# First attention: ScalarE copies an even pair's scores out of their banks first and does the preceding odd pair's exponential second

## The chip, the cores and the metric

One core of a Trainium2 chip runs the whole kernel, in one launch. The metric is the device time of a launch in microseconds (us). The core's engines run side by side, each through its own list of instructions in order, and wait for one another by semaphores: PE (TensorE, matmuls), ACT (ScalarE), DVE (VectorE), POOL (GpSimd) and SP (SyncE, which starts most transfers).

## What is computed

The kernel computes two layers, each x + s * silu(f): s is an attention over the normalised rows, f a mixture of experts on the same rows. The change lies in the attention of the first layer: 16 batch entries of 256 rows and 128 columns, 16 heads of 8 columns, with a bias that depends on the distance of the two rows.

```python
def proj(W, b):
    y = x @ W.T + b
    return y.reshape(B, S, N_HEADS, D_K).transpose(0, 2, 1, 3)
Q, K, V = (proj(Wq, bq), proj(Wk, bk), proj(Wv, bv))
scores = jnp.einsum('bhqd,bhkd->bhqk', Q, K) / math.sqrt(D_K)
scores = scores + _rel_bias_matrix(rel_bias, S)[None]
attn = jax.nn.softmax(scores, axis=-1)
out = jnp.einsum('bhqk,bhkd->bhqd', attn, V)
out = out.transpose(0, 2, 1, 3).reshape(B, S, D_MODEL)
return out @ Wo.T + bo
```

Behind it come the experts of the first layer, the second layer's dense and routed experts, a second attention of another form, and the last sums.

## The kernel before

Each engine's list of work is written out by hand as a Python block that issues instructions in order; semaphores (the dictionary `a`, names such as "B" or "PV") tie the lists together. A later instruction of an engine never overtakes an earlier one that waits.

The first attention goes through 16 items, one per batch entry b. In each there are eight pairs of heads, t = 0 to 7, and for each pair the scores are computed twice. One set, in row form, is for item b + 1 and serves only to find each row's maximum (`max_scores`, lines 691 and 697 on PE, `reduce_maxima`, line 1500 on DVE). The other, transposed, is for item b and goes on to the exponentials (`exp_scores`, line 722, four matmuls into `wide[2]`, two PSUM banks that all pairs share). The maxima reach the second set as one more row of its operands: PE turns them (line 710), ACT copies them (`copy_maxima`, line 1068) and SP moves them into place.

Since all pairs share `wide[2]`, it must be emptied before the next pair's scores may be written. For even t ACT does this (`take_scores`, line 1084, "Sa"), and POOL adds the bias afterwards in SBUF (`add_bias_pool`, line 571, "Sp"). For odd t DVE takes the scores out and adds the bias in one instruction (`add_bias`, line 1509, "Sv"). Then ACT does the exponentials in place (`exponentials`, line 1091, "E"). `exp_scores` of an odd pair waits for "Sa", of an even pair for "Sv". The copies are in a ring of eight buffers, one per pair.

When two pairs' exponentials are there, PE multiplies them with the values (`weigh_values`, line 736, four groups of 16 matmuls per item; the last column of the values is one and gives the denominators). Its first wait is

```python
def weigh_values(b, u, gr):
    pe.wait_ge(a["E"], b * NPAIR + (2 * gr + 2))
```

ACT copies each group's result out (`copy_group`, line 1074), PE turns the four (`transpose_outputs`, line 747), DVE divides (`normalise_outputs`, lines 1518 and 1520), PE turns back (line 756), ACT adds the values' bias (line 1078), and PE applies the output weights (line 763).

On PE an item is written as: for each t, `exp_scores(b, t)`, then `max_scores(b + 1, t)`, and behind these at t = 1 the group 3 of the values of item b - 1, at t = 3 `transpose_outputs(b - 1)` and group 0 of item b, at t = 5 group 1, at t = 7 group 2. In the first four items DVE also does the routing of the experts between its pieces, and from the fifth on POOL scatters rows to the experts between its bias additions. The last item has no maxima to compute ahead.

ACT's list for one item is the function `attend_act`; the order of its lines is the order of ACT's work. The order of the exponentials is 7 and 6 of the item before, then 1, 0, 3, 2, 5, 4.

Of the kernel before, what the change touches and what calls it, by code (L numbers as in the profile page):

```python
# [126 lines left out]
def build(nc, x, wpack, vectors, shb, relb, wcat0, wcat1, out):  # L127
# [10 lines left out]
    with ctx:  # L138
# [850 lines left out]
        def _(act):  # L989
# [68 lines left out]
            def fetch_values(n, u):  # L1058
                if not isinstance(n, int) or n >= 2:
                    act.wait_ge(a["PV"], n * 4 - 4)  # L1060
                src = vall[:, 2 * n:2 * n + 2, :] if isinstance(n, int) else vall[:, bass.ds(n * 2, 2), :]
                A(vaug[u][:, :, :, 0:DK], src.rearrange("p k (h d) -> p k h d", d=DK), ACT.Copy).then_inc(a["v_sb"], 1)

            def copy_maxima(n, g):
                act.wait_ge(a["mT"], n * 2 + (g + 1))
                if not isinstance(n, int) or n:
                    act.wait_ge(a[f"M{g}"], n * 32)
                A(nmaxT[g][0:H0 // 2, :], PX.bitcast(bf16)[0:H0 // 2, 0:S], ACT.Copy).then_inc(a["nmT"], 1)

            def copy_group(b, gr, first=False):  # L1070
                act.wait_ge(a["PV"], b * 4 + (gr + 1))
                if not first:
                    act.wait_ge(a["To"], b + 1)
                A(oT[:, gr, :], PO[:, 0:S], ACT.Copy).then_inc(a["oTs"], 1)

            def add_value_bias(b):
                act.wait_ge(a["Tn"], b + 1)
                A(onT, PX[:, 0:2 * P], ACT.Identity, bias=bv_c).then_inc(a["onT"], 1)

            def take_scores(b, t):  # L1080
                act.wait_ge(a["B"], b * NPAIR + (t + 1))
                if not isinstance(b, int) or b:
                    act.wait_ge(a["PV"], b * 4 + (t // 2 - 3))
                A(scores[t], wide[2][:, :], ACT.Copy).then_inc(a["Sa"], 1)  # L1084

            def exponentials(b, t):
                if t % 2:
                    act.wait_ge(a["Sv"], b * (NPAIR // 2) + (t // 2 + 1))
                else:
                    act.wait_ge(a["Sp"], b * (NPAIR // 2) + (t // 2 + 1))  # L1090
                A(scores[t], scores[t], ACT.Exp).then_inc(a["E"], 1)  # L1091

            def attend_act(b, u, back=2, ahead=True):
                if back:
                    exponentials(b - 1, 7)
                take_scores(b, 0)
                if back:
                    copy_group(b - 1, 2, back < 2)
                    exponentials(b - 1, 6)
                copy_maxima(b, 1)  # L1100
                exponentials(b, 1)
                take_scores(b, 2)
                if back:
                    copy_group(b - 1, 3, back < 2)
                exponentials(b, 0)
                if ahead:
                    fetch_values(b + 1, 1 - u)
                exponentials(b, 3)
                take_scores(b, 4)
                copy_group(b, 0, not back)  # L1110
                exponentials(b, 2)
                if ahead:
                    copy_maxima(b + 1, 0)
                exponentials(b, 5)
                take_scores(b, 6)
                copy_group(b, 1, not back)
                exponentials(b, 4)
                if back:
                    add_value_bias(b - 1)
# [4 lines left out]
            fetch_values(0, 0)  # L1124
            copy_maxima(0, 0)
            attend_act(0, 0, back=0)
            attend_act(1, 1, back=1)
            with act.Fori(0, NB // 2 - 2) as it:
                attend_act(it * 2 + 2, 0)
                attend_act(it * 2 + 3, 1)  # L1130
# [53 lines left out]
            for j in range(NDJ):  # L1184
                gelus(moe[1], j, j % NWB, 16)
                if j in TURN:
                    b = TURN[j]
# [666 lines left out]
```

## Time and profile before

| | us |
|---|---|
| median of 3 runs | 948.71 (943.68 to 951.04) |
| the profiled execution | 951.69 |
| its span, first to last instruction | 949.6 |
| PE busy in the span | 768.1 (81%) |
| DVE, ACT, POOL busy | 570.5, 492.6, 448.1 |
| mean granted TensorE clock | 0.868 |

The profile is of one execution. A row of the timeline gives an instruction's start in us from the span's start, how long it took, its line, what it writes and reads, and in brackets how long its engine idled before it and what ended that. Similar instructions that follow one another are one row with their count. Lengths include a tail that the engine's next instruction overlaps, so that the distance from start to start is the better measure of what an instruction takes in a chain. A row of the windows gives a stretch and its length, the busy time (and count of instructions) of PE, its weight loads, DVE, ACT and POOL in it, the granted clock of TensorE (1.00 is 2.4 GHz) the share of the transfer engines that were busy, and GB/s.

### The profile page before, as it was taken

How to read it: one execution, taken by the hardware profiler on the slowest of the kernel's cores; microseconds unless marked ns; L12 is line 12 of the kernel's file. 1: busy time of each engine (PE TensorE's matmuls, PEld its weight loads, DVE VectorE, ACT ScalarE, POOL GpSimd, SP SyncE). 2: the span in 40 equal slices, each digit the busy share in tenths (PEclk: the TensorE clock that was granted, in tenths of full speed). 3: DMA queues.
4: the chain of work that ended last, by engine and by line, in shares of the span. 5: the costliest groups of instructions: out<-in, count | busy, mean ns of one | idle time of the engine just before them, and what ended most of it. 6: DMA issues, size and time to landing. Idle time of an engine off the chain costs nothing.

```text
span 949.6 us, 17751 instructions
## 1 busy us (share of the span) xinstructions
PE 768.1 (81%) x5562; PEld 521.4 (55%) x5562; DVE 570.5 (60%) x1300; ACT 492.6 (52%) x959; POOL 448.1 (47%) x394
## 2 busy tenths in 40 slices
PE   1746878889999999997699989959992895999950
PEld 0533123324333333333599978849982874899950
DVE  6646888878777777772143437673626796343325
ACT  0534355457777766775444434747770163555531
POOL 7800345258777877773055544430002764355540
PEclk9978788779888988886699999979995987999985
DMA  6587542102121221107477787760000113687737
GB/s 200 175 214 223 192 147 91 35 20 73 53 66 57 61 65 52 59 28 258 132 235 231 221 256 228 213 202 7 2 1 14 54 47 109 199 232 234 224 123 192
DMA packets 119152, 124.09 MB, mean 131 GB/s; under 512 B 11312, under 2 KB 100064, under 8 KB 119104
## 3 DMA queue, kind: packets, MB, share of 16 engines
q1 hardware_dynamic: 110976, 106.71, 38.4%
q0 software_dynamic: 8128, 16.78, 5.0%
q8 instruction: 25, 0.41, 0.2%
q14 instruction: 23, 0.19, 0.1%
HBM read 82.50 MB, written 40.81 MB: 130 GB/s over the span
## 4 chain that ended last, share of the span: by engine, by line
PE 62%; DVE 13%; issue 6%; POOL 5%; DMA 5%; ACT 5%; SPq 4%; ACTq 0%; POOLq 0%; DVEq 0%
PE wide L816 15%; PE wide L827 15%; PE wide L736 6%; PE wide L691 6%; POOL xg_dram L563 5%; PE wide L722 4%; PE wide L747 4%; PE wide L697 3%; ACT work L1084 2%; SPq L371 2%; DVE work L1500 2%; PE wide L881 2%; DMA stk_dram<-yy 1%; PE wide L890 1%; DVE yy L1509 1%
## 5 line engine op out<-in xcount | busy, mean ns | idle before, releaser
L607 POOL DMA_INDIRECT yg_dram<-work x138 | 134.6, 975 | 176.2 <-DVE work L1598 153.8
L1147 ACT ACTIVATE work<-wide,work 128x256 f32<-128x256 f32 x324 | 133.2, 472 | 137.0 <-PE wide L816 135.9
L1500 DVE TENSOR_REDUCE work<-wide 128x4 bf16<-128x1024 f32 x128 | 156.6, 1227 | 62.0 <-PE wide L697 61.6
L827 PE MATMUL wide<-work 128*128 128x128 f32 x1296 | 159.4, 277 | 0.0
L827 PEld LDWEIGHTS wide<-work 128*128 128x128 f32 x1296 | 153.8, 194 | 0.6
L816 PE MATMUL wide<-xT,work 128*128 128x256 f32 x552 | 137.6, 394 | 8.1 <-DMA work<-in_wcat 4.7
L571 POOL TENSOR_TENSOR work<-work,biasT 128x1024 f32<-128x1024 f32 x32 | 75.9, 2372 | 98.9 <-ACT work L1084 98.4
L816 PEld LDWEIGHTS wide<-xT,work 128*128 128x128 f32 x552 | 103.7, 198 | 22.5 <-DMA work<-in_wcat 6.5
L571 POOL TENSOR_TENSOR yy<-yy,biasT 128x1024 f32<-128x1024 f32 x32 | 75.5, 2361 | 60.1 <-ACT yy L1084 60.0
L691 PE MATMUL wide<-biasA,turnb 128*128 128x512 bf16 x256 | 91.5, 445 | 6.6 <-DVE wide L1491 5.6
L1091 ACT ACTIVATE yy<-yy 128x1024 f32<-128x1024 f32 x64 | 67.5, 1057 | 42.8 <-DVE yy L1509 42.8
L722 PE MATMUL wide<-work 49*128 49x256 bf16 x512 | 57.8, 310 | 33.8 <-DVE yy L1509 15.0
L1583 DVE COPY xT<-wide 128x256 f32<-128x256 f32 x69 | 29.2, 424 | 88.4 <-PE wide L838 88.3
L1091 ACT ACTIVATE work<-work 128x1024 f32<-128x1024 f32 x64 | 67.6, 1056 | 17.5 <-DVE work L1509 17.5
L563 POOL DMA_INDIRECT xg_dram<-bufB,sloti x64 | 63.0, 984 | 13.5 <-issue 12.8
L722 PEld LDWEIGHTS wide<-work 49*128 49x128 bf16 x512 | 15.4, 98 | 81.7 <-issue 29.8
L1595 DVE TENSOR_TENSOR work<-wide,work 128x256 f32<-128x256 f32 x69 | 29.2, 424 | 48.8 <-PE wide L827 48.7
L563 POOL DMA_INDIRECT xg_dram<-bufC,sloti x52 | 50.6, 973 | 15.8 <-issue 15.2
L697 PE MATMUL wide<-work 48*128 48x256 bf16 x512 | 55.6, 300 | 0.0
L697 PEld LDWEIGHTS wide<-work 48*128 48x128 bf16 x512 | 15.1, 97 | 67.7 <-issue 67.7
L1084 ACT ACTIVATE yy<-wide 128x1024 f32<-128x1024 f32 x32 | 32.6, 1019 | 37.0 <-PE wide L722 36.7
L559 POOL TENSOR_SCALAR bufC<-tokf 128x32 f32<-128x32 f32 x2 | 0.7, 326 | 99.7 <-DVE widx L1466 97.5
(277 smaller groups left out, 1310.3 us busy)
## 6 DMA issues: line engine op xcount, KB each, us to landing
work<-in_wcat SPq DMA_DIRECT2D x73, 578.0 KB
work<-stk_dram SPq DMA_DIRECT2D x128, 96.0 KB
xg_dram<-empty SPq DMA_DIRECT2D x35, 260.0 KB, 3.2
work<-xg_dram SPq DMA_DIRECT2D x69, 130.0 KB
yy<-yg_dram SPq DMA_DIRECT2D x14, 512.0 KB, 6.6
stk_dram<-yy SPq DMA_DIRECT2D x32, 192.0 KB, 2.1
stk_dram<-yy SPq DMA_DIRECT2D x32, 128.0 KB, 2.1
biasT<-ext_dram SPq DMA_DIRECT2D x1, 3072.0 KB, 12.2
```

The costliest lines, as they stand in the source:

```text
L563: g.indirect_dma_start(out=xg_dram[l], out_offset=bass.IndirectOffsetOnAxis(ap=sloti[k][:, t:t + 1].bitcast(u32), axis=0), in_=xn_sb[l][:, ...
L571: g.tensor_tensor(sc, sc, bass.AP(tensor=bt.tensor, offset=bt.offset + S - 1, ap=[list(bt.ap)[0], [BW, 2], [P, 2], [-1, S]]), ALU.add).the ...
L607: g.indirect_dma_start(out=yg_dram[l], out_offset=bass.IndirectOffsetOnAxis(ap=yid[v][:, s_:s_ + 1].bitcast(u32), axis=0), in_=yb[u][:, s_ ...
L691: mm(PA[t % 2][:, e * 2 * S:(e + 1) * 2 * S], turnb[:, :], bass.AP(tensor=b_.tensor, offset=b_.offset, ap=[list(b_.ap)[0], [P, 2], [1, S]] ...
L697: last = mm(PA[t % 2][:, (2 * e + c) * S:(2 * e + c + 1) * S], qst[u][pair_rows(e, TROWS), t, qt * P:(qt + 1) * P], kst[u][pair_rows(e, TR ...
L722: last = mm(PB[:, (2 * e + k) * S:(2 * e + k + 1) * S], kst[u][pair_rows(e), t, k * P:(k + 1) * P], qst[u][pair_rows(e), t, :], start=True ...
L736: last = mm(PO[32 * i:32 * i + DK + 1, 0:S], vaug[u][:, k, 4 * gr + i, :], sc[:, at:at + S], start=(k == 0), stop=(k == 1))
L816: last = mm(HP[u][c // 2][:, (c % 2) * TS:(c % 2 + 1) * TS], wb[v][:, c * P:(c + 1) * P], rows, start=True, stop=True)
L827: last = mm(YP[u][:, s_ * D:(s_ + 1) * D], hb[u][:, c, s_ * P:(s_ + 1) * P], wb[v][:, HID + c * D:HID + (c + 1) * D], start=(c == 0), stop ...
L1091: A(scores[t], scores[t], ACT.Exp).then_inc(a["E"], 1)
L1147: A(hb[u][:, c, :], bank[2 + 2 * u + c // 2][:, (c % 2) * TS:(c % 2 + 1) * TS], ACT.Gelu, bias=wb[v][:, bc:bc + 1]).then_inc(m["gelu"], 1)
L1500: V.tensor_reduce(nmax[:, :, 2 * t:2 * t + 2].rearrange("p c e -> p e c"), wide[t % 2][:, :].rearrange("p (e c k) -> p e c k", e=2, c=2), ...
```

## The change

In ACT's list for an item, each of the four copies of an even pair's scores (`take_scores`) now stands ahead of the exponential of the odd pair that precedes it in time (`exponentials` of 7, 1, 3 and 5), instead of behind it. The order of the copies among themselves and of the exponentials among themselves is the same; no instruction is added or taken out, and the lists of the other engines are as they were.

```diff
@@ -1091,28 +1091,27 @@
                 A(scores[t], scores[t], ACT.Exp).then_inc(a["E"], 1)
 
             def attend_act(b, u, back=2, ahead=True):
+                take_scores(b, 0)
                 if back:
                     exponentials(b - 1, 7)
-                take_scores(b, 0)
-                if back:
                     copy_group(b - 1, 2, back < 2)
                     exponentials(b - 1, 6)
                 copy_maxima(b, 1)
+                take_scores(b, 2)
                 exponentials(b, 1)
-                take_scores(b, 2)
                 if back:
                     copy_group(b - 1, 3, back < 2)
                 exponentials(b, 0)
                 if ahead:
                     fetch_values(b + 1, 1 - u)
+                take_scores(b, 4)
                 exponentials(b, 3)
-                take_scores(b, 4)
                 copy_group(b, 0, not back)
                 exponentials(b, 2)
                 if ahead:
                     copy_maxima(b + 1, 0)
+                take_scores(b, 6)
                 exponentials(b, 5)
-                take_scores(b, 6)
                 copy_group(b, 1, not back)
                 exponentials(b, 4)
                 if back:
```

On ACT at the start of item b = 1: the row of line 1084 copies pair 0's scores of this item, the moved row of line 1091 (waiting for "Sv") is the exponential of pair 7 of item 0.

```order
-L1091 ACTIVATE yy<-yy 128x1024 [waits attend0_Sv]
 L1084 ACTIVATE work<-wide2 128x1024 [waits attend0_PV,attend0_B]
+L1091 ACTIVATE yy<-yy 128x1024 [waits attend0_Sv]
 L1074 ACTIVATE work<-wide3 128x256 [waits attend0_PV]
 L1091 ACTIVATE yy<-yy 128x1024 [waits attend0_Sp]
 L1068 ACTIVATE work<-wide3 8x256 [waits attend0_M1,attend0_mT]
-L1091 ACTIVATE work<-work 128x1024 [waits attend0_Sv]
 L1084 ACTIVATE work<-wide2 128x1024 [waits attend0_PV,attend0_B]
+L1091 ACTIVATE work<-work 128x1024 [waits attend0_Sv]
```

The exponential of the odd pair 7 moved behind the copy of pair 0, so that it now stands directly ahead of the group's copy (1074) and of the exponential of pair 6 (waiting for "Sp").

On ACT further on in the same item: from the values' fetch (1062) on, the copies of the pairs 4 and 6 (1084) and the exponentials of the pairs 3, 2, 5 and 4 (1091).

```order
 L1062 ACTIVATE work<-yy 128x32x8 [waits attend0_PV]
-L1091 ACTIVATE work<-work 128x1024 [waits attend0_Sv]
-L1084 ACTIVATE yy<-wide2 128x1024 [waits attend0_PV,attend0_B]
+L1084 ACTIVATE yy<-wide2 128x1024 [waits attend0_PV,attend0_B]
+L1091 ACTIVATE work<-work 128x1024 [waits attend0_Sv]
 L1074 ACTIVATE work<-wide3 128x256 [waits attend0_To,attend0_PV]
 L1091 ACTIVATE work<-work 128x1024 [waits attend0_Sp]
 L1068 ACTIVATE work<-wide3 8x256 [waits attend0_M0,attend0_mT]
-L1091 ACTIVATE yy<-yy 128x1024 [waits attend0_Sv]
-L1084 ACTIVATE yy<-wide2 128x1024 [waits attend0_PV,attend0_B]
+L1084 ACTIVATE yy<-wide2 128x1024 [waits attend0_PV,attend0_B]
+L1091 ACTIVATE yy<-yy 128x1024 [waits attend0_Sv]
```

The copies moved ahead of the exponentials of the odd pairs 3 and 5; behind them follow, as before, a group's copy and the exponential of the even pair.

## Rows read from the trace of the kernel before

**Rows 1.** Windows, one per item b = 5 to 14: length, busy time by engine, PEclk, DMA
```profile
224.47:242.61 18.14, 17.02 (x176) 6.92 (x172) 15.12 (x16) 14.16 (x21) 15.36 (x11) 1.00 0.22 67
...
403.32:423.79 20.47, 19.83 (x170) 7.70 (x171) 15.09 (x16) 14.26 (x21) 15.35 (x11) 0.83 0.11 34
sum 199.32, PE 191.27 PEld 73.93 DVE 150.68 ACT 142.10 POOL 154.23; mean PE 19.13 PEld 7.39 DVE 15.07 ACT 14.21 POOL 15.42
```

**Rows 2.** Timeline of PE over item b = 5: start, length, instruction, idle before
```profile
227.70 1.05 PE L736 MATMUL wide<-yy,work 128*9 128x256 f32 x16
228.69 0.39 PE L722 MATMUL wide<-work 49*128 49x256 bf16 x4
...
230.62 0.39 PE L722 MATMUL wide<-work 49*128 49x256 bf16 x4 [0.68 <-ACT work L1084]
...
231.81 1.98 PE L747 MATMUL wide<-ident,work 128*128 128x36 f32 x16
233.71 1.05 PE L736 MATMUL wide<-work 128*9 128x256 f32 x16
234.69 0.39 PE L722 MATMUL wide<-work 49*128 49x256 bf16 x4
...
237.50 1.05 PE L736 MATMUL wide<-work 128*9 128x256 f32 x16
238.49 0.39 PE L722 MATMUL wide<-work 49*128 49x256 bf16 x4
...
240.41 0.39 PE L722 MATMUL wide<-work 49*128 49x256 bf16 x4 [0.30 <-ACT yy L1084]
...
241.62 1.05 PE L736 MATMUL wide<-yy,work 128*9 128x256 f32 x16
```

**Rows 3.** Timeline of ACT over the same item
```profile
228.60 1.06 ACT L1091 ACTIVATE work<-work 128x1024 f32<-128x1024 f32 x1 [0.34 <-DVE work L1509]
229.56 1.00 ACT L1084 ACTIVATE work<-wide 128x1024 f32<-128x1024 f32 x1
...
232.40 1.06 ACT L1091 ACTIVATE work<-work 128x1024 f32<-128x1024 f32 x1 [0.31 <-DVE work L1509]
235.21 1.02 ACT L1084 ACTIVATE yy<-wide 128x1024 f32<-128x1024 f32 x1 [1.75 <-PE wide L722]
236.13 0.38 ACT L1074 ACTIVATE work<-wide 128x256 f32<-128x256 f32 x1
236.39 1.06 ACT L1091 ACTIVATE work<-work 128x1024 f32<-128x1024 f32 x1
...
240.51 1.06 ACT L1091 ACTIVATE yy<-yy 128x1024 f32<-128x1024 f32 x1
```

**Rows 4.** Timelines of PE and ACT at the start of the last item, b = 15
```profile
426.92 1.05 PE L736 MATMUL wide<-yy,work 128*9 128x256 f32 x16 [0.62 <-ACT yy L1091]
...
424.64 1.01 ACT L1084 ACTIVATE work<-wide 128x1024 f32<-128x1024 f32 x1
...
425.81 1.06 ACT L1091 ACTIVATE yy<-yy 128x1024 f32<-128x1024 f32 x1
```

**Rows 5.** Timeline of PE in item b = 7
```profile
269.21 0.39 PE L722 MATMUL wide<-work 49*128 49x256 bf16 x4 [0.65 <-ACT work L1084]
...
270.39 2.33 PE L747 MATMUL wide<-ident,work 128*128 128x36 f32 x16
...
278.81 1.05 PE L736 MATMUL wide<-work 128*9 128x256 f32 x16
```

**Rows 6.** Windows of one microsecond, one of them in item b = 7
```profile
272.00:273.00 1.00, 1.00 (x8) 0.71 (x11) 0.33 (x2) 0.05 (x1) 0.76 (x1) 0.50 0.63 183
```

**Rows 7.** Timeline of PE where item b = 4 starts
```profile
204.06 0.61 PE L722 MATMUL wide<-work 49*128 49x256 bf16 x4 [4.26 <-DVE yy L1509]
```

## The prediction

> **What bounds the kernel now.** I read the cores and the page first (one core, span 949.6 us), then the windows item by item in the first attention, then the timelines of PE and ScalarE (ACT) over one item, then the stretches that differ. An item is one batch entry b, and is cut at its e0; e0 to e7 are its groups of scores for the exponentials (L722, one per head pair t), T0, T2, T4, T6 ScalarE's copies of the even pairs (L1084), x0 to x7 the exponentials (L1091), w0 to w3 the groups of values (L736). w_g waits for the exponentials of pairs 2g and 2g+1.
>
> Ten items, b = 5 to 14, run without routing work between them: 199.32 us together, 18.14 us for the first, at full clock, with PE busy 17.02, and 20.47 for the last, at a mean granted clock of 0.83 [rows 1]. Two of the ten are like the first, seven like the last, one lies between. So PE bounds this stage, with VectorE at 15.1 and ACT at 14.2 of 18.1 us. In the fast item PE waits for ACT twice: 0.68 us ahead of e3, which needs the bank that T2 empties, and 0.30 ahead of e7, which needs T6 [rows 2]. Those waits the change addresses: ACT began T2 at 229.56, straight behind x1, which ran from 228.60 [rows 3], while e2 had begun at 228.69 [rows 2].
>
> What decides is elsewhere in the same rows. x2 began at 236.39 and w1 at 237.50, 1.11 later; x4 began at 240.51 and w2 at 241.62, 1.11 later [rows 2, 3]. In the last item, where PE has less to do, the same 1.11 from x6 (425.81) to w3 (426.92) ends an idle PE's wait of 0.62 us for ACT [rows 4]. So 1.11 is what an exponential takes until its values' group can go, and in the fast item w1 and w2 have no slack: they start as PE gets there and as ACT gets done. The odd exponential costs nothing now because it runs while ACT would wait for PE: x3 ran from 232.40, and T4 still waited 1.75 us for e4 [rows 3].
>
> **The change part by part.** No instruction is added or removed; four exponentials per item, x7 of the item before and x1, x3, x5, move from ahead of a copy to behind it. ACT works in order, so each then stands between the copy and the even exponential that the next w needs. A copy waits for its e, its e waits (on PE, in order) for the w before, and that w waits for the even exponential. That closes a ring in each quarter of an item, of durations that the rows give: w to e 0.99 (237.50 to 238.49), e to T 0.52 (234.69 to 235.21), T to the next on ACT 0.92 (235.21 to 236.13), an odd exponential 0.96 (228.60 to 229.56), the copy of a group 0.26 (236.13 to 236.39), 1.11 to the next w: 4.76 us [rows 2, 3].
>
> From an even e to the next w this is 0.52 + 0.92 + 0.96 + 0.26 + 1.11 = 3.77. Set against what these stretches take in the fast item [rows 2]:
> e0 to w3: 3.23 now, 3.77 then, +0.54.
> e4 to w1: 2.81 now, 3.77 then, +0.96.
> e6 to w2: 3.13 now, 3.77 then, +0.64.
> e2 to w0: 5.02 now. Here PE has its own long path, for L747 with its 1.90 us stands ahead of w0: e2 to T2 0.52, T2 to e3 1.06, e3 to L747 1.19, some 0.05 because the copy of group 3 is later, 1.90: 4.72, a gain of 0.30.
> Sum: +1.84, an item at full clock of 19.98 us instead of 18.14. PE would wait some 0.5, 1.0 and 0.6 us ahead of w3, w1 and w2, and 0.4 instead of 0.68 ahead of e3.
>
> What else moves. POOL adds the bias between the copy of an even pair and its exponential; from T4 to x4 there are 5.3 us now (235.21 to 240.51 [rows 3]) and 4.76 + 0.92 + 0.96 + 0.26 = 6.9 then, so this stays hidden, and with 15.36 us of work per item [rows 1] POOL has room in 20. VectorE's bias addition, on which the odd exponentials wait, is now done earlier than they are asked for. The copies of the maxima, which SP's transfers wait for, stay behind the same even exponentials and shift with PE; so do their users e0 and e4.
>
> The sum over the stage:
> Ten items at full clock: 10 x 19.98 = 199.8 against 199.32, +0.5. The clock had cost the kernel before what the ring costs now.
> Slow stretches of the clock, not shown for the new order. In the slow items the granted clock falls to 0.50, the lower level (1.2 of 2.4 GHz), while L747 runs or just behind it [rows 6]; ahead of it stands the wait for T2, 0.65 us in this item, and L747 to w1 takes 8.42 us (270.39 to 278.81) [rows 5] against 5.69 (231.81 to 237.50) [rows 2]. In the new order this stretch takes 1.90 + 4.76 = 6.66 at full clock, so that a slow stretch costs 1.8, not 2.7. Bounds: none in ten, 0; one in each, +18. The wait ahead of e3 shrinks by some 40%, while L747 stays; I take three in ten, +5.4.
> Items 0 to 4. VectorE's routing work holds PE up in them (4.26 us at 204.06 [rows 7]), and much of the rest is at the lower clock, where PE covers the ring. I take two items' worth (the fast parts of b = 1 and b = 4), 2 x 1.84 = +3.7; bounds 0 and 5 x 1.84 = 9.2.
> The last item. PE has no maxima to compute ahead there and waits for ACT already [rows 4]: each of four quarters grows by the 0.96 of the odd exponential, less 0.3 because T0 (424.64 [rows 4], 0.85 behind e0, with which the tenth item of rows 1 ends at 423.79) no longer stands behind x7: +3.5. Nothing hides this, since the experts' loads wait for the last item's result.
> Together +13.1 us. The profiled execution took 951.69 us (span 949.6 and 2.1 around it), so 964.8; it stands 3.0 above the median of 948.71, which I put down to the varying count of slow stretches and carry over: 961.8, say 962.
>
> One rule of the skill speaks against the change. The Trainium skill, "TensorE: Matmul & The Clock Gate", section "A second HAM failure mode: psum-queue depth-cycling", says that a PE which idles briefly but often between groups of matmuls makes its clock swing between the two levels. The new order has more such short waits (2.5 us per item against 1.0); by that rule every item would have its slow stretch, the first rival below. The trace agrees in part: most of the ten items had one with two short waits [rows 5, 6], the first had the same waits and none [rows 1, 2].
>
> **The rivals.**
> *A slow stretch in every item.* +0.5 + 18 + 3.7 + 3.5 = +25.7, 977 on the profiled execution, 974 on the median. For it: eight of ten items have one now, and the waits grow. Against it: the fall came at L747 behind the wait ahead of e3 [rows 5, 6], and just that wait shrinks.
> *No slow stretch at all.* +7.7: 959 or, on the median, 956, which is within 1%. For it: the two items at full clock, with 0.68 us ahead of e3. Against it: the new waits.
> *The copies win: faster.* If the odd exponential found cover behind the copy, as it has ahead of it now, e3 and e7 would lose their waits of 0.68 and 0.30, 11 items x 0.98 = 10.8 us, and some of the slow stretches would go with the wait ahead of e3 (2.3 us each, half of eight: 9). That gives 929 to 938. The place is w1: it decides whether x2 can start 0.96 later without w1 noticing. The rows show 1.11 from x2 to w1 and no slack, so this needs PE to come to w1 about 1 us later by itself, which it does at the lower clock alone (8.42 against 5.69).
> *The order hardly matters.* If most of the stage ran at the lower clock, PE would cover ring and waits alike: within 5 us of before. Against it: each slow item still has half its length at full clock.
>
> **How the numbers follow.** Forecast, a handful of slow stretches: 0.48. Slow in every item: 0.20. None: 0.20. Hardly matters: 0.05. Faster: 0.07. A measurement tells about 1% (9.5 us) from no change. The forecast and the slow rival lie above 958.2: 0.68 slower. None and hardly matters: 0.25. Faster 0.07. The range leaves out the faster rival and the outer part of "hardly matters" and of the slow one: 953 to 974.
>
> **What would show it right or wrong.** Right: at full clock an item takes 20.0 us; PE idles ahead of w1 and w2, released by the exponentials; the wait ahead of e7 is gone and that ahead of e3 shorter; ACT goes copy, odd exponential, group copy, even exponential without a gap, then waits for PE. Wrong: fast items at 18 us or less, x2 done long before PE reaches w1; or items near 22 us, with the clock at its lower level in each, which would mean that the clock's share is mis-sized; or the difference outside this stage.

## The result, and the profile after

The changed kernel takes 968.53 us, median of ten runs (966.65 to 970.0); the kernel before 948.87, median of ten (943.68 to 953.81). The ratio is 1.0202, its interval 1.0181 to 1.0224, clear of 1: slower, by 19.7 us. The forecast was 962.0, its range 953 to 974.

First the groups by line, which tell where engines wait. Columns: line, engine, operation, tiles, count, busy us and mean ns, then the idle time just ahead of these instructions and what ended it. Of the kernel before, the values' groups on PE and the exponentials and copies on ACT:

```profile
L1091 ACT ACTIVATE work<-work 128x1024 f32<-128x1024 f32 x64 | 67.6, 1056 | 17.5 <-DVE work L1509 17.5
L1091 ACT ACTIVATE yy<-yy 128x1024 f32<-128x1024 f32 x64 | 67.5, 1057 | 42.8 <-DVE yy L1509 42.8
L736 PE MATMUL wide<-work 128*9 128x256 f32 x512 | 44.1, 474 | 0.6 <-ACT work L1091 0.6
L736 PE MATMUL wide<-yy,work 128*9 128x256 f32 x512 | 37.6, 412 | 2.5 <-ACT yy L1091 2.5
L1084 ACT ACTIVATE yy<-wide 128x1024 f32<-128x1024 f32 x32 | 32.6, 1019 | 37.0 <-PE wide L722 36.7
L1084 ACT ACTIVATE work<-wide 128x1024 f32<-128x1024 f32 x32 | 32.3, 1010 | 6.9 <-PE wide L722 6.9
```

The same groups of the changed kernel:

```profile
L1091 ACT ACTIVATE work<-work 128x1024 f32<-128x1024 f32 x64 | 67.3, 1053 | 0.0
L1091 ACT ACTIVATE yy<-yy 128x1024 f32<-128x1024 f32 x64 | 67.2, 1052 | 0.0
L736 PE MATMUL wide<-yy,work 128*9 128x256 f32 x512 | 39.6, 430 | 20.3 <-ACT yy L1091 20.3
L736 PE MATMUL wide<-work 128*9 128x256 f32 x512 | 38.1, 421 | 13.7 <-ACT work L1091 13.7
L1084 ACT ACTIVATE yy<-wide 128x1024 f32<-128x1024 f32 x32 | 32.8, 1024 | 77.1 <-PE wide L722 77.1
L1084 ACT ACTIVATE work<-wide 128x1024 f32<-128x1024 f32 x32 | 32.8, 1024 | 57.6 <-PE wide L722 57.6
```

ACT's busy times are as they were. Its idle time has moved: none is left ahead of an exponential (60.3 us before), 134.7 stand ahead of the copies (43.9 before), where ACT waits for PE's scores. And PE now waits 34.0 us for exponentials ahead of the values' groups, against 3.1. That is the trade in one view: the copy goes early, and the exponential that PE needs next goes late.

The windows of the items b = 5 to 14, to be read against [rows 1]: the second item, one of the two with a stretch at the lower clock, and the sum of the ten.

```profile
255.96:275.95 19.99, 17.23 (x174) 6.89 (x171) 15.09 (x16) 13.92 (x20) 15.31 (x11) 1.00 0.19 58
...
335.75:356.94 21.19, 18.68 (x174) 7.15 (x170) 15.08 (x16) 13.92 (x20) 15.38 (x11) 0.92 0.18 54
...
sum 201.62, PE 175.10 PEld 69.48 DVE 150.83 ACT 139.19 POOL 153.28; mean PE 17.51 PEld 6.95 DVE 15.08 ACT 13.92 POOL 15.33
```

A full-clock item takes 19.9 to 20.0 us (the last of the ten 19.6), 18.14 before. Eight of the ten are at full clock, two fall to a mean of 0.92; before, two were at full clock. PE is busy 175.1 us in the ten, 191.3 before, and still they take 2.3 us more. Where PE is busy 17.5 of 20.2 us and no other engine over 15.4, no engine is the bound of the stage, but a ring of waits.

The timeline of PE over the item of the first of these rows, b = 6, against [rows 2], from e0 to the next e0:

```profile
255.96 0.39 PE L722 MATMUL wide<-work 49*128 49x256 bf16 x4
...
259.80 1.05 PE L736 MATMUL wide<-yy,work 128*9 128x256 f32 x16 [0.47 <-ACT yy L1091]
260.78 0.39 PE L722 MATMUL wide<-work 49*128 49x256 bf16 x4
...
262.38 0.39 PE L722 MATMUL wide<-work 49*128 49x256 bf16 x4 [0.34 <-ACT work L1084]
...
263.67 1.97 PE L747 MATMUL wide<-ident,work 128*128 128x36 f32 x16
265.57 1.05 PE L736 MATMUL wide<-work 128*9 128x256 f32 x16
266.55 0.39 PE L722 MATMUL wide<-work 49*128 49x256 bf16 x4
...
270.31 1.05 PE L736 MATMUL wide<-work 128*9 128x256 f32 x16 [0.91 <-ACT work L1091]
271.29 0.39 PE L722 MATMUL wide<-work 49*128 49x256 bf16 x4
...
274.97 1.05 PE L736 MATMUL wide<-yy,work 128*9 128x256 f32 x16 [0.86 <-ACT yy L1091]
275.95 0.39 PE L722 MATMUL wide<-work 49*128 49x256 bf16 x4
```

The third quarter of the same item on ACT, against [rows 3]: T4, x3, the copy of group 0, x2, the copy of the maxima, T6.

```profile
267.07 1.02 ACT L1084 ACTIVATE yy<-wide 128x1024 f32<-128x1024 f32 x1 [2.28 <-PE wide L722]
267.99 1.05 ACT L1091 ACTIVATE work<-work 128x1024 f32<-128x1024 f32 x1
268.93 0.38 ACT L1074 ACTIVATE work<-wide 128x256 f32<-128x256 f32 x1
269.20 1.06 ACT L1091 ACTIVATE work<-work 128x1024 f32<-128x1024 f32 x1
270.14 0.36 ACT L1068 ACTIVATE work<-wide 8x256 bf16<-8x256 bf16 x1
271.73 1.02 ACT L1084 ACTIVATE yy<-wide 128x1024 f32<-128x1024 f32 x1 [1.23 <-PE wide L722]
```

From 267.07 to 270.31 one can walk the ring, the closed chain of waits through the two engines: the copy (0.92 to the next start), the odd exponential (0.94), the group's copy (0.27), the even exponential at 269.20, and w1 at 270.31, 1.11 later. ACT then stands still from 270.50 to 271.73, because e6 waits on PE behind w1. Stretch by stretch the item takes e0 to w3 3.84 (3.77 forecast), e2 to w0 4.79 (4.72), e4 to w1 3.76 (3.77), e6 to w2 3.68 (3.77).

### The profile page after: what moved, and what is told of

It is laid out like the page before. It is cut to its first block, busy times and chain, and to the rows that moved or that the text cites. A ratio compares the mean times of both kernels' runs of the same rounds, so it can differ in the third digit from the quotient of the medians.

```text
span 969.3 us, 17751 instructions
## 1 busy us (share of the span) xinstructions
PE 754.9 (78%) x5562; PEld 517.4 (53%) x5562; DVE 575.0 (59%) x1300; ACT 488.4 (50%) x959; POOL 448.0 (46%) x394
## 4 chain that ended last, share of the span: by engine, by line
PE 53%; DVE 13%; ACT 10%; issue 10%; POOL 5%; DMA 5%; SPq 4%; ACTq 0%; POOLq 0%; DVEq 0%
PE wide L816 15%; PE wide L827 15%; PE wide L736 7%; POOL xg_dram L563 5%; ACT yy L1091 4%; PE wide L722 3%; PE wide L747 3%; PE wide L691 2%; SPq L371 2%; DVE work L1499 2%; ACT work L1091 2%; PE wide L881 2%; ACT work L1074 1%; DMA stk_dram<-yy 1%; PE wide L697 1%
## 5 line engine op out<-in xcount | busy, mean ns | idle before, releaser
L691 PE MATMUL wide<-biasA,turnb 128*128 128x512 bf16 x256 | 86.6, 423 | 6.8 <-DVE wide L1490 5.9
L1084 ACT ACTIVATE work<-wide 128x1024 f32<-128x1024 f32 x32 | 32.8, 1024 | 57.6 <-PE wide L722 57.6
L736 PE MATMUL wide<-yy,work 128*9 128x256 f32 x512 | 39.6, 430 | 20.3 <-ACT yy L1091 20.3
```

What stands on the lines that cost most here:

```text
L691: mm(PA[t % 2][:, e * 2 * S:(e + 1) * 2 * S], turnb[:, :], bass.AP(tensor=b_.tensor, offset=b_.offset, ap=[list(b_.ap)[0], [P, 2], [1, S]] ...
L736: last = mm(PO[32 * i:32 * i + DK + 1, 0:S], vaug[u][:, k, 4 * gr + i, :], sc[:, at:at + S], start=(k == 0), stop=(k == 1))
```

## The experiments

The theory: the ring sets a full-clock item, each stretch from an even e to the next w taking the larger of the ring's 3.77 us and PE's own work there; and the clock's slow stretches give part of the loss back. Rivals: each early copy has a price of its own, whatever the others do; or the loss is the clock's, or lies outside the ten items.

All kernels below are the kernel before with ACT's order made a choice per pair (`early` names the pairs whose copy goes first), and the first edit is

```diff
+            def copy_and_exponential(b, t, early, back=True):
+                if t in early:
+                    take_scores(b, t)
+                if t:
+                    exponentials(b, t - 1)
+                elif back:
+                    exponentials(b - 1, 7)
+                if t not in early:
+                    take_scores(b, t)
...
-            def attend_act(b, u, back=2, ahead=True):
+            def attend_act(b, u, back=2, ahead=True, early=(4,)):
...
-                exponentials(b, 3)
-                take_scores(b, 4)
+                copy_and_exponential(b, 4, early)
```

with the same replacement at the pairs 0, 2 and 6. Times are medians beside runs of the kernel before on the same chip: of ten runs, of four for the pair 2, the pairs 4 and 6, the new order from item 4 on and pair 2 from item 4 on, and of a single run for the two repeats. Ratios stand with their interval. A low-clock item is one of the ten with a mean granted clock under 0.95; such counts are of one trace of each kernel.

### One pair at a time

**Pair 4 alone** (the edit above).

> Only the copy of pair 4 goes ahead of the exponential of pair 3; the other three stay as before. Ring theory: the loss is made where the odd exponential gets between a copy and the even exponential that the next values' group waits for, so here e4 to w1 takes 3.77 instead of 2.81 us and an item at full clock 18.14 + 0.96 = 19.1 us, with PE idle about 0.95 us ahead of w1, released by ACT; time some 5 to 15 us above the kernel before, by how many items keep a slow stretch. Clock theory: the order matters only through the slow stretches of the clock; items at full clock stay at 18.1 us and only their number changes.

953.83 us, ratio 1.002 (0.999 to 1.0051). PE of a full-clock item, from the group e4 on:

```profile
239.21 0.39 PE L722 MATMUL wide<-work 49*128 49x256 bf16 x4
...
242.96 1.05 PE L736 MATMUL wide<-work 128*9 128x256 f32 x16 [0.90 <-ACT work L1091]
243.94 0.39 PE L722 MATMUL wide<-work 49*128 49x256 bf16 x4
...
245.50 0.39 PE L722 MATMUL wide<-work 49*128 49x256 bf16 x4
...
246.69 1.05 PE L736 MATMUL wide<-yy,work 128*9 128x256 f32 x16
```

e4 to w1 is 3.75, as the ring has it. But e7 (245.50) no longer waits, and e6 to w2 (243.94 to 246.69) takes 2.75 instead of 3.13: w1's lateness gave ACT the time to be done with T6. The item takes 18.68, +0.54, where the stretch by itself gives +0.94.

**Pair 2 alone, pair 0 alone, pair 6 alone** (each against the kernel of pair 4)**:**

```diff
-            def attend_act(b, u, back=2, ahead=True, early=(4,)):
+            def attend_act(b, u, back=2, ahead=True, early=(2,)):
```

(and `(0,)`, `(6,)`).

> Only the copy of pair 2 goes ahead of the exponential of pair 1. Ring theory: here PE has 1.90 us of L747 ahead of w0, which covers the odd exponential, so e2 to w0 takes 4.72 instead of 5.02 us, an item at full clock 17.8 us, and PE idles ahead of e3 some 0.37 instead of 0.68 us; time 1 to 9 us below the kernel before, more if slow stretches go with the shorter wait. Rival, each copy put first costs its share (a quarter of 1.84): an item at full clock 18.6 us and the time 4 to 6 us above.

> Only the copy of pair 0 goes ahead of the exponential of pair 7 of the item before. Ring theory: e0 to w3 takes 3.77 instead of 3.23 us, an item at full clock 18.7 us, PE idles about 0.5 us ahead of w3; time 2 to 9 us above the kernel before. Clock theory: full-clock items stay at 18.1 us.

> Only the copy of pair 6 goes ahead of the exponential of pair 5. Ring theory: the wait of 0.30 us ahead of e7 goes, but e6 to w2 takes 3.77 instead of 3.13 us, an item at full clock 18.8 us, PE idles about 0.9 us ahead of w2; time 3 to 10 us above the kernel before. Clock theory: full-clock items get shorter by the 0.30 us of the wait ahead of e7, to 17.8 us.

Pair 2: 939.61 us, 0.988 (0.9828 to 0.9933), faster than the kernel before by its interval, though by less than 2%; full-clock items 17.90 to 18.0. Pair 0: 941.84 us, 0.9919 (0.9881 to 0.9956); items 18.31 to 18.40. Pair 6: 946.39 us, 0.9981 (0.9948 to 1.0015); items 18.67. The waits are where the table of stretches puts them: with pair 2 the one ahead of e3 shrinks from 0.68 to 0.34; with pair 0 a wait ahead of w3 comes; with pair 6 one ahead of w2. Pair 0's w3 and, 2.6 us on, its e3, in a full-clock item:

```profile
231.88 1.05 PE L736 MATMUL wide<-yy,work 128*9 128x256 f32 x16 [0.38 <-ACT yy L1091]
...
234.46 0.39 PE L722 MATMUL wide<-work 49*128 49x256 bf16 x4 [0.34 <-ACT work L1084]
```

Here too the next wait pays part of the new one back (0.34 ahead of e3, 0.68 before). The four alone come to 0.54 - 0.19 + 0.22 + 0.53 = +1.1 per full-clock item, against +1.8 for all together. So the full-clock items of the pairs 4 and 0 were forecast about 0.4 us too long; those of the pairs 2 and 6 came within 0.2.

The times from 939.6 to 953.8 don't follow the items' lengths, and all but pair 2's were missed: pair 4 lies 4 us above the median beside it (5 to 15 expected), pair 0 lies 8 below it (2 to 9 above expected) and pair 6 lies 3 below it (3 to 10 above expected), though both lengthen a full-clock item. The clock is the larger part of these differences. Low-clock items among the ten: 8 before, 6 with pair 4, 4 with pair 2, 2 with pair 6, 1 with pair 0. The mean granted clock of all timed runs goes the same way: its median is 0.879 in the kernel before beside them, 0.878 with pair 4, and 0.892 to 0.894 with the pairs 2, 0 and 6.

### Two pairs at a time

Does the sum of the singles hold, or the ring? Against the kernel of pair 4 again:

```diff
-            def attend_act(b, u, back=2, ahead=True, early=(4,)):
+            def attend_act(b, u, back=2, ahead=True, early=(4, 6)):
```

(and `(0, 2)`).

> Only the copies of the pairs 4 and 6 go first. Theory A, the ring stretch by stretch: both stretches grow by what the prediction's table gives (0.96 and 0.64), so a full-clock item takes 18.14 + 1.60 = 19.7 us, PE waits 0.9 ahead of w1 and 0.6 to 0.9 ahead of w2, nothing ahead of e7, 0.6 ahead of e3. Theory B, each early copy costs what it cost alone (0.54 and 0.53): 19.2 us. Time: at most two slow items in ten as in the changed kernel, 948 to 956 us by A, 944 to 951 by B.

> Only the copies of the pairs 0 and 2 go first. Theory A, the ring: 18.14 + 0.54 - 0.30 = 18.4 us for a full-clock item, since the wait ahead of e3 can shrink only once. Theory B, as much as each alone (+0.22 and -0.19): 18.1 to 18.2 us. Both: 0.4 to 0.5 us of PE waiting ahead of w3, 0.34 ahead of e3, 0.30 ahead of e7, none ahead of w1 and w2. Time: 938 to 946 us; if the clock's slow stretches follow the wait ahead of e3 alone, no more than four of the ten items have one.

With the pairs 4 and 6 full-clock items take 19.60 (ring 19.7, singles 19.2). The third quarter on, on PE:

```profile
283.06 0.39 PE L722 MATMUL wide<-work 49*128 49x256 bf16 x4
...
286.81 1.05 PE L736 MATMUL wide<-work 128*9 128x256 f32 x16 [0.91 <-ACT work L1091]
287.80 0.39 PE L722 MATMUL wide<-work 49*128 49x256 bf16 x4
...
291.47 1.05 PE L736 MATMUL wide<-yy,work 128*9 128x256 f32 x16 [0.86 <-ACT yy L1091]
```

e4 to w1 is 3.75 and e6 to w2 3.67: what pair 4 alone got back behind w1 is now held by the ring. With the pairs 0 and 2 the items take 18.42 to 18.51 (ring 18.4, singles 18.1 to 18.2). So the ring is the rule, and a price per copy is not: a single copy is cheap only as long as the wait behind it has something to give back.

The times were missed, both on the low side. The pairs 4 and 6: 966.8 us, 1.0166 (1.0116 to 1.0216), as slow as all four, with 948 to 956 expected: six of its ten items are low-clock ones, not at most two. The pairs 0 and 2: 949.8 us, 1.0006 (0.998 to 1.0031), with 938 to 946 expected: two low-clock items, the ten in 187.3 us, but its item 5 begins at 231.39 us (224.47, 227.63 and 227.27 in three traces with the old order up to there), and its last item takes 34.10 us from e0 to the last L763, against 29.39. Nothing in one full-clock item tells these two.

### Where in the 16 items

The new order in the items 0 to 3 only, in all from item 4 on, and in the last only; and the kernel before once more. The edit of the second:

```diff
-            attend_act(0, 0, back=0)
-            attend_act(1, 1, back=1)
-            with act.Fori(0, NB // 2 - 2) as it:
-                attend_act(it * 2 + 2, 0)
-                attend_act(it * 2 + 3, 1)
-            attend_act(NB - 2, 0)
-            attend_act(NB - 1, 1, ahead=False)
+            attend_act(0, 0, back=0, early=())
+            attend_act(1, 1, back=1, early=())
+            attend_act(2, 0, early=())
+            attend_act(3, 1, early=())
+            with act.Fori(1, NB // 2 - 2) as it:
+                attend_act(it * 2 + 2, 0, early=(0, 2, 4, 6))
+                attend_act(it * 2 + 3, 1, early=(0, 2, 4, 6))
+            attend_act(NB - 2, 0, early=(0, 2, 4, 6))
+            attend_act(NB - 1, 1, ahead=False, early=(0, 2, 4, 6))
```

The other two differ in the sets alone; in the repeat nothing is edited.

> The new order in items 0 to 3 alone, the old one from item 4 on. If the new order loses only where an item is not held up by DVE's routing or by the lower clock: +1 to +4 us on the time. If it makes items 0 to 3 some 9 us longer, as the two first profiles differ: +7 to +11 us.

> The old order in items 0 to 3, the new one from item 4 on. By the sum of the prediction and the changed kernel's item lengths (19.9 to 20.0 us at full clock, few slow stretches): item 4 costs 1.8 to 2.2, the ten items 0 to 6, the last item 3.5 to 4.9: +8 to +13 us. If the changed kernel's loss lies mostly behind item 4: +15 to +18 us.

> The new order in the last item alone. Ring theory: PE waits for ACT in each quarter there already, so each grows by the odd exponential, +3.5 to +5 us on the time, and PE waits 1.55 instead of 0.61 us ahead of w1 and w2. Rival: the experts' first loads hide the end of the attention, +0 to +1 us.

> The kernel before once more, for a second profile. Item b = 2 began at 147.28 us in its first profile, at 156.26 in the changed kernel's, and at 152.3 to 153.7 in the four kernels with a single pair changed. If the first profile had a lucky start (routing pieces on DVE that happened not to meet POOL's additions), item b = 2 begins here at 150 us or later; if the new order itself makes items 0 and 1 some 9 us longer, it begins near 147 us again.

Items 0 to 3: 951.54 us, 1.0019 (0.9966 to 1.0072), single runs from 944 to 964. From item 4: 962.85 us, 1.0162 (1.0093 to 1.023), +14.4 us, between the two expected ranges. The last only: 954.96 us, 1.007 (1.0039 to 1.0101), +6.5 us where 3.5 to 5 was expected; in its trace the last item takes 33.24 us from e0 to the last L763, 3.8 more than before. The two parts, +3.0 and +14.4, come to 17.4 of the 19.7. From item 4 without the last it is then 14.4 - 6.5 = 7.9. The first by itself is inconclusive as a time, but not as a trace: its item 5 begins at 231.83 us, against 227.63 in the repeat of the kernel before and 227.27 where only the last item is new, some 4.4 later, and its ten items, which have the old order, had a low clock in four only and took less. Sums of the windows of the ten, in the repeat of the kernel before, then in that with the new order in the items 0 to 3:

```profile
sum 201.67, PE 194.00 PEld 74.68 DVE 150.67 ACT 142.12 POOL 154.05; mean PE 19.40 PEld 7.47 DVE 15.07 ACT 14.21 POOL 15.41
```

```profile
sum 190.63, PE 181.40 PEld 71.66 DVE 150.67 ACT 141.64 POOL 154.05; mean PE 18.14 PEld 7.17 DVE 15.07 ACT 14.16 POOL 15.40
```

The same ten items in the same order, 11 us apart: nine low-clock items against four. The repeat took 953.88 us. Its item 2 begins at 152.72 us, 147.28 in the first trace: the first had a short item 0 (24.2 us; 27.6 to 28.6 in the other four traces with the old order there), as the first of the two expectations had it.

### Only the move that gains

```diff
-                attend_act(it * 2 + 2, 0)
-                attend_act(it * 2 + 3, 1)
+                attend_act(it * 2 + 2, 0, early=(2,))
+                attend_act(it * 2 + 3, 1, early=(2,))
```

with the items 0 to 3 ahead of the loop in the old order and the last two items like the loop's.

> Only the copy of pair 2 goes first, and only from item 4 on; items 0 to 3 have the old order. If the gain of this one move lies in the ten items without routing, the time is that of the one move in all items, 937 to 942 us, and the ten items are at 17.9 to 18.0 us at full clock with at most five slow ones. If it came from the items with routing, 946 to 951 us.

937.24 us (935.26 to 937.61), ratio 0.9859 (0.981 to 0.9907): the lowest median of all, though its interval and that of pair 2 in all items overlap; 31 us below the changed kernel, and by its interval faster than the kernel before, by less than 2%. Windows of its first and last of the ten items, and their sum:

```profile
227.38:245.27 17.89, 17.07 (x174) 6.91 (x171) 15.08 (x16) 14.04 (x21) 15.31 (x11) 1.00 0.24 68
...
388.76:406.40 17.64, 16.96 (x175) 6.88 (x172) 15.12 (x16) 14.12 (x21) 15.34 (x11) 1.00 0.13 41
sum 179.02, PE 170.95 PEld 69.06 DVE 150.94 ACT 140.48 POOL 153.97; mean PE 17.09 PEld 6.91 DVE 15.09 ACT 14.05 POOL 15.40
```

All ten at full clock: 20.3 us less than in [rows 1], of which ten times 0.2 is the shorter item and the rest the clock. The gain lies in the ten items, as the first of the two expectations had it, though with no low-clock item, where up to five were allowed for: most of it is the clock's, some 2 us the order's.

### The changed kernel once more

> The changed kernel once more, for one profile. If the 11 us that items 0 to 4 gained in its first profile belong to the order, its e0 of item 5 lies again at 234 to 237 us and two or three of ten items are slow; if they belong to where the clock stood when that execution began, e0 of item 5 lies at 228 to 232 us.

965.51 us. Item 5 begins at 234.40 us, and two of ten items are at a low clock. So the loss in the items 0 to 4 belongs to the order. This trace also shows what it is made of. PE in the items 0 and 3:

```profile
117.54 1.05 PE L736 MATMUL wide<-work 128*9 128x256 f32 x16 [0.91 <-ACT work L1091]
...
207.03 1.05 PE L736 MATMUL wide<-yy,work 128*9 128x256 f32 x16 [0.86 <-ACT yy L1091]
```

These are w1 of item 0 and w2 of item 3, waiting for the exponential as in a full-clock item, in items that were counted as covered. Over the items 0 to 4 PE waits 6.3 us for exponentials ahead of the values' groups here, and not at all in the repeat of the kernel before; its waits ahead of e3 and e7 shrink by 1.1.

## Why the prediction was right, and where its terms were off

**The bound and the ring: right.** PE waits ahead of w3, w1 and w2 by 0.38 to 0.47, 0.91 and 0.86 us (0.5, 1.0 and 0.6 forecast, the last without the 0.30 ahead of e7 that it takes over), ahead of e3 by 0.34 (0.4), and not ahead of e7; ACT goes copy, odd exponential, group copy, even exponential without a gap. The item takes 19.9 to 20.0 us (19.98). The two-pair kernels show that the stretches are what adds up, not the moves. What the prediction's table did not say, and the single moves showed: a wait that is made late in one stretch is partly repaid in the next while that next one has slack.

**The rival "the copies win": false in this kernel, for the reason given.** w1 does notice x2 coming late, by 0.91 us.

**The clock: right in kind.** Three slow stretches of 1.8 us in ten were forecast, two came, of 1.2 and 1.3 us (21.19 and 21.32 against some 20.0). Over all traces with the new order from item 5 on there are 2, 2 and 3 low-clock items, with the old order 8, 9, 7 and 4. So the ten items went from a mean of 197.1 us (four traces) to 202.1 (three), +5.0, where the ring alone is worth ten times 1.8. The forecast was +5.9; the pair of profiles shown gives +2.3, because the kernel before was caught there with 8 of them.

The first rival, a slow stretch in every item, fell with this. It rested on the Trainium skill, "TensorE: Matmul & The Clock Gate", section "A second HAM failure mode: psum-queue depth-cycling", which tells of a kernel in which short idling between groups of matmuls makes the clock swing. Read as a rule that more such waits bring more slow stretches, the traces don't bear it out here: the new order waits 2.6 us per item in four places, the old one 1.0 us in two, and the new one has fewer low-clock items.

**The items 0 to 4: the mis-sized term, and with it most of the miss.** The prediction put "I take two items' worth (the fast parts of b = 1 and b = 4)", +3.7, with 9.2 as the upper bound. From e0 of item 0 to e0 of item 5 the old order takes 121.17, 123.35 and 124.18 us (three traces), the new one 132.22 and 131.32: +8.9, close to that bound. Item by item, between the two repeats (8.0 in all): 28.57 to 29.62, 19.87 to 21.99, 28.10 to 27.88, 27.23 to 29.19, 19.58 to 22.64. The items 1 and 4 gave 5.2 of it; the items 3 and 0, which were put down as covered by routing work and by the lower clock, another 3.0. Between two pieces of routing they too run through quarters at full clock, and there the ring is as long as anywhere: the 6.3 us that PE waits for exponentials, less the 1.1 that it saves ahead of e3 and e7, are some 5.2 of the 8.0. The rest is not taken apart. The clock has a part in it: in item 3 the stretch from e4 to w1 grew from 3.25 to 4.40 us with no wait ahead of w1, and the item's mean granted clock is 0.73, 0.83 in the repeat of the kernel before.

The e0 of item 0 and of item 5, in the repeat of the kernel before, then in that of the changed kernel:

```profile
104.28 0.61 PE L722 MATMUL wide<-work 49*128 49x256 bf16 x4 [2.18 <-DMA work<-work]
227.63 0.39 PE L722 MATMUL wide<-work 49*128 49x256 bf16 x4
```

```profile
103.08 0.39 PE L722 MATMUL wide<-work 49*128 49x256 bf16 x4 [2.58 <-DMA work<-work]
234.40 0.39 PE L722 MATMUL wide<-work 49*128 49x256 bf16 x4
```

**The last item: the ring right, the clock left out.** +3.5 forecast; from e0 to the last L763 it takes 34.27, against 29.39 ([rows 4] begin it), +4.9, and 34.92 in the repeat, +5.5. The quarters grow about as forecast. In the repeat e0 to w3 takes 0.54 us more, e4 to w1 0.94 and e6 to w2 0.95, where PE waits 1.55 us instead of 0.61 for the exponentials, and e2 to L747, which now waits for the copy of group 3, 0.89 more: 3.3 together. The other 2.2 stand in L747 and w0, which run at the lower clock there (3.56 and 1.83 us from start to start, 1.91 and 1.28 before). The prediction's sum had no clock term for this item. In the first profile of the changed kernel the clock falls earlier still: the group w3 of the last item is at the lower level already (1.90 us, 1.05 before), and so is L747 behind it.

```profile
441.35 1.90 PE L736 MATMUL wide<-yy,work 128*9 128x256 f32 x16 [1.56 <-ACT yy L1091]
...
446.13 3.63 PE L747 MATMUL wide<-ident,work 128*128 128x36 f32 x16 [0.61 <-ACT work L1074]
...
455.40 1.90 PE L736 MATMUL wide<-work 128*9 128x256 f32 x16 [1.55 <-ACT work L1091]
```

Summed over the two profiles: 0.5 ahead of item 0, 11.1 in the items 0 to 4, 2.3 in the ten, 4.9 in the last, 0.9 behind it: 19.7, where the forecast had 0 + 3.7 + 5.9 + 3.5 + 0 = 13.1. Against this pair of profiles the forecast had 3.6 us too much for the ten items and 7.4 too little for the items 0 to 4. These errors go against each other, so that the time still lay in the range is in part luck.

**What stays open.** Why an item falls to the lower clock and its like does not. In all 56 low-clock items of the fourteen traces the granted clock fell to 0.50 while L747 ran, in one of them (pair 6, item 11) 0.01 us behind its end. Where PE waits 0.56 to 0.68 us for T2 ahead of it, 42 of 70 items fell (before and its repeat, old order in the ten items twice, pair 4, pair 6, pairs 4 and 6); where it waits 0.26 to 0.34, 14 of 70 (the changed kernel and its repeat, new order from item 4, pair 0, pair 2, pairs 0 and 2, pair 2 late). That fits the wait as a part of the cause. It does not settle it: one order of the ten items had four such items and then none (pair 2), another nine and four, and 42 in 70 is 2 in ten with pair 6, whose ten timed runs have as high a granted clock (0.889 to 0.896) as those of pair 0 (0.887 to 0.895).

## What to carry to other kernels

A wait that one engine can be relieved of by going earlier is only worth it if what goes later has slack: add up the closed ring of waits through both engines, stretch by stretch, and compare each stretch with what it takes now, and test the moves of a change one by one, for of the four here one shortened the item. Alone it gained 1.2 to 1.4%, most of that by the clock, where all four together lost 2%. Look for the ring also in stages that seem covered by other work, between the pieces of that work. And where the clock has two levels, count slow stretches over several traces before a single profile's sum is believed: ten equal items took 190.6 to 201.7 us in one order.

## What the runs showed of the hardware

An order with more and longer waits of PE had the higher mean granted clock: 0.889 in the profile of the changed kernel (span 969.3 us), 0.882 to 0.893 over its twelve runs, and 0.868 in that of the kernel before (949.6), 0.863 to 0.891 over the 57 runs of it beside the experiments. In the ten items the ring cost 18 us and the sum grew by 5.0 in the mean, so the clock refunded some 13. Each fall of the clock in the ten items came at one place, L747, the 16 matmuls of 128x36 in f32 behind e3 (56 of 56); why there, no run shows.

Some of DVE's two-operand instructions of the routing, with all operands in SBUF, stretch when they start while POOL adds. In the repeat of the changed kernel, one that takes 0.43 us in the kernel before, and the addition of the bias on POOL beside it:

```profile
108.72 2.61 DVE L1348 TENSOR_TENSOR rt<-rt,tmpb 128x256 f32<-128x256 f32 x1
```

```profile
108.69 2.35 POOL L571 TENSOR_TENSOR work<-work,biasT 128x1024 f32<-128x1024 f32 x1 [1.64 <-ACT work L1084]
```

The DVE instruction began 0.03 us behind POOL's and ended 0.29 behind it. The Trainium skill, "SBUF — State Buffer", section "SBUF: two separate sides", says that GpSimd and an instruction of VectorE with two SBUF inputs exclude one another on a port pair that they share, each for its whole length; these rows agree. In item 0 of both traces of the changed kernel four such instructions meet POOL's additions (2.57 to 2.61, 2.62 and 1.82 us where 0.42 to 0.43 is usual, and one of 1.08 to 1.09); in the repeat of the old order two (2.23 and 2.27) and a third of 1.36, in its first trace one (2.23). Beside POOL, DVE's reductions (0.42) and its additions out of PSUM (1.22) kept their length. Item 0 took 24.17 and 28.57 us in two runs of the kernel before; of these 4.4 us some 2.8 stand in such rows (2.23 + 2.27 + 1.36 - 3 x 0.42 against 2.23 - 0.42); that they delay the item by as much is not shown.
